# Scharr filters as four fp32 matmuls an image over strips of a grey image re-read from DRAM

**Profile.** The page is one execution under the profiler, slowest core; times in us unless marked ns, Lnnn a source line. Parts: engine busy times, 40 slices in busy tenths (PEclk is TensorE's granted clock), DMA queues, the critical chain, the costliest instruction groups (busy, mean ns, idle before and its releaser), DMA issues.

```text
span 1582.1 us, 35425 instructions
## 1 busy us (share of the span) xinstructions
PE 1536.0 (97%) x12356; PEld 1422.4 (90%) x12356; DVE 1175.7 (74%) x2802; ACT 485.0 (31%) x1636; POOL 398.9 (25%) x359
## 2 busy tenths in 40 slices
PE   4999999999999999999899999999999999999996
PEld 4899999999999999998799999999999999999994
DVE  6576666667666666766788877888878888778875
ACT  3355555555555555545611011000111001110000
POOL 1454444444444444444300000000000000000001
PEclk8999999999999999999799999999999999999998
DMA  6323223222322222222510000000000000000000
GB/s 202 83 74 85 73 77 80 71 66 73 82 72 78 78 72 64 76 63 63 156 48 17 8 7 7 7 0 7 7 7 7 7 0 7 7 7 7 0 8 14
DMA packets 72168, 73.66 MB, mean 47 GB/s; under 512 B 12371, under 2 KB 67257, under 8 KB 72121
## 3 DMA queue, kind: packets, MB, share of 16 engines
q1 hardware_dynamic: 58296, 56.25, 13.6%
q10 hardware_dynamic: 12544, 12.58, 2.6%
q0 software_dynamic: 1280, 4.20, 0.8%
HBM read 26.55 MB, written 4.19 MB: 19 GB/s over the span
## 4 chain that ended last, share of the span: by engine, by line
PE 94%; DVE 2%; issue 1%; ACT 1%; DMA 1%; SPq 1%; POOL 1%; DVEq 0%; ACTq 0%; POOLq 0%
PE bank L1558 33%; PE bank L1175 19%; PE bank L1603 11%; PE bank L1220 8%; PE bank L1261 5%; PE bank L1247 5%; PE bank L1153 5%; PE bank L1231 3%; PE bank L1591 1%; PE bank L1576 1%; PE bank L479 1%; PE bank L1584 0%; PE bank L469 0%; PE bank L1159 0%; PE bank L1568 0%
## 5 line engine op out<-in xcount | busy, mean ns | idle before, releaser
L1558 PE MATMUL bank<-me,mx_hi 128*128 128x384 f32 x2048 | 533.3, 342 | 0.1
L1558 PEld LDWEIGHTS bank<-me,mx_hi 128*128 128x128 f32 x2048 | 370.6, 189 | 21.3 <-DVE part L1441 0.6
L1441 DVE SCALAR_TENSOR_TENSOR part<-bank,share,part 128x384 f32<-128x384 f32 x448 | 276.0, 617 | 111.9 <-PE bank L1558 97.4
L1558 PE MATMUL bank<-me,mx_lo 128*128 128x384 f32 x1024 | 345.2, 337 | 0.0
L703 POOL TENSOR_TENSOR rotated<-own_part,other_part 128x512 f32<-128x512 f32 x128 | 168.2, 1314 | 368.2 <-DVE other_part L953 368.1
L793 ACT ACTIVATE prob<-masked,neg_max 128x128 f32<-128x128 f32 x512 | 198.1, 391 | 58.2 <-DVE neg_max L966 58.2
L1484 DVE SCALAR_TENSOR_TENSOR out_part<-bank,share_n,out_part 128x256 f32<-128x256 f32 x448 | 193.7, 478 | 14.9 <-PE bank L1603 9.6
L1558 PEld LDWEIGHTS bank<-me,mx_lo 128*128 128x128 f32 x1024 | 192.7, 188 | 0.0
L1361 POOL TENSOR_TENSOR work<-out_part 128x512 f32<-128x512 f32 x16 | 20.6, 1284 | 593.6 <-DVE out_part L1484 593.6
L1175 PE MATMUL bank<-x_hi,w_hi 128*128 128x256 f32 x512 | 156.4, 305 | 2.2 <-DVE x_lo L943 2.2
L708 POOL TENSOR_TENSOR prob<-prob,inv_total 128x512 f32<-128x512 f32 x128 | 142.7, 1115 | 37.1 <-DVE inv_total L972 36.6
(11 more groups left out here) (158 smaller groups left out, 2911.2 us busy)
## 6 DMA issues: line engine op xcount, KB each, us to landing
qk<-rotated SPq DMA_DIRECT2D x512, 64.0 KB, 2.0
x_in<-in_x ACTq DMA_DIRECT2D x16, 768.0 KB, 4.8
v_cross<-v SPq DMA_DIRECT2D x128, 64.0 KB, 2.0
out<-work POOLq DMA_DIRECT2D x16, 256.0 KB, 2.6
work<-in_w_moe SPq DMA_DIRECT2D x9, 384.0 KB, 4.0
qk<-in_w_qkv SPq DMA_DIRECT2D x8, 384.0 KB, 5.4
raw<-in_w_moe SPq DMA_DIRECT2D x7, 384.0 KB, 3.4
raw<-in_w_moe_out SPq DMA_DIRECT2D x4, 512.0 KB, 4.0
```

What stands on the lines that cost most here:

```text
L1441: nc.vector.scalar_tensor_tensor(out=(qkv if e == EXPERTS - 1 else part)[:, t, :], in0=src, scalar=by, in1=part[:, t, :], op0=ALU.mult, op ...
L1558: last = nc.tensor.matmul(dst, s[:, ct, t * P:(t + 1) * P], w[:, e, ct, :], start=(n == 0), stop=(n == 3 * CT - 1))
```

**Old kernel.**

- device time, median of 3: 1582.92 us (1582.64 to 1584.45)
- profiled execution: span 1582.1 us
- PE busy: 1536.0 us, 97% of the span
- DVE busy: 1175.7 us, 74%
- ACT busy: 485.0 us, 31%
- POOL busy: 398.9 us, 25%
- chain that ended last: PE 94%; the band matmuls (L1153) 5%
- PE's waits for other engines, 60 to 680 us: 1.9 us in all
- granted TensorE clock: 0.9 of full or more in nearly every slice, 0.8 in the first

**Reference program.**

```python
# x is (16, 3, 256, 256); scharr is (2, 1, 3, 3)
gray = jnp.einsum('bchw,c->bhw', x, (0.2989, 0.587, 0.114))[:, None]
edges = conv_general_dilated(gray, scharr, window_strides=(1, 1), padding='SAME')
h = abs(edges).sum(axis=1) / 2                 # (16, 256, 256): 256 tokens of 256 columns an image
h = h + attention(layernorm(h), w_qkv, w_out)  # 16 heads of 64, window of 64, rotary
h = h + moe_attention(layernorm(h), ...)       # 16 experts of width 128
```

**Change tried.** The grey image is stored to a DRAM tensor `padded` with a border of zeros. Three DMAs an image read it back: partition 36*dx + r of `stack` holds rows r, r + 32, r + 64, ... of the padded image, shifted by dx columns, so that 108 partitions hold all taps of eight strips of 32 rows. One plain fp32 matmul with a 108x64 matrix (two filters, 32 rows each) over 512 columns gives one strip of both tiles. The two matmuls of one half write partitions 0 to 63 and 64 to 127 of one bank. ACT reads the results in eight pieces of 32 partitions. The splits of image and bands, the halo and its DMAs are gone. The two halves run in steps p = 0 and p = 1 of the body, where the filters were in step 2.

```diff
-            for at, gray_part in zip(HALO_AT, (gray_hi, gray_lo, gray_hi)):
-                for k, (p, t) in enumerate(((0, 1), (P - 1, 0))):
-                    ...
-                    eng.dma_start(halo[at + 3 * k:at + 3 * k + 3, k, :].bitcast(F32), shifted)\
-                        .then_inc(halo_loaded, 16)
+        def store_gray(eng, f):
+            eng.wait_ge(gray_done, f + 1)
+            positive(eng, stack_loaded, 16 * TAPS * f)
+            eng.dma_start(padded[1:ROWS + 1, :].rearrange("(t p) c -> p t c", p=P), gray[:, :, :])\
+                .then_inc(gray_stored, 16)
+        def load_stack(eng, f):
+            ...
+            eng.wait_ge(gray_stored, 16 * (f + 1))
+            positive(eng, conv_done, 2 * f)
+            for dx in range(TAPS):
+                strips = bass.AP(tensor=padded.tensor, offset=padded.offset + dx,
+                                 ap=[[COLS + 2, REACH], [STRIP * (COLS + 2), TT * STRIPS], [1, COLS]])
+                eng.dma_start(stack[REACH * dx:REACH * (dx + 1), :, :, :].rearrange("k t s c -> k (t s) c"), strips)\
+                    .then_inc(stack_loaded, 16)
...
             def body(n, edges, load):            # SyncE
                 for g in range(GROUPS):
-                    if edges and g == 0:
-                        load_halo(sp, n + 2)
+                    if load and g == 2:
+                        store_gray(sp, n + 3)
+                    if load and g == 3:
+                        load_stack(sp, n + 3)
                     move_rotated(n + 1, g)
                     move_values(n + 1, g)
...
-            def gray_high(f):                    # ScalarE
-                ...
-                nc.scalar.activation(gray_hi[:, :, :], gray[:, :, :], ACT.Copy).then_inc(gray_hi_done, 1)
-            def edge_size(f, which):
-                ...
-                nc.scalar.activation(abs_e[:, which, :, :], src[:, :].rearrange("p (t c) -> p t c", t=TT),
-                                     ACT.Abs, scale=0.5).then_inc(abs_done, 1)
+            def edge_size(f, half, side):
+                if side == 0:
+                    act.wait_ge(conv_done, 2 * f + half + 1)
+                    if half == 0:
+                        positive(act, h_done, f)
+                strip = 2 * half + side
+                for which in range(2):
+                    at = (2 * side + which) * STRIP
+                    last = nc.scalar.activation(
+                        abs_e[strip * STRIP:(strip + 1) * STRIP, which, :, :],
+                        conv_bank(f, half)[at:at + STRIP, :].rearrange("p (t c) -> p t c", t=TT), ACT.Abs, scale=0.5)
+                if side == 1:
+                    last.then_inc(abs_done, 1)
...
             def body(n, edges, load):
                 for p in range(PAIRS):
-                    if edges and p == 2:
-                        exponent(n, p + 1, range(BLOCKS))
-                        edge_size(n + 2, 0)
-                        edge_size(n + 2, 1)
-                        transposed(n, p)
...
                     else:
                         transposed(n, p)
                         exponent(n, p + 1, range(BLOCKS))
+                    if edges and p == 0:
+                        edge_size(n + 2, 0, 0)
+                    if edges and p == 2:
+                        edge_size(n + 2, 1, 1)
                     if p == 1:
                         values(n + 1, 0)
                     split_o(n, p)
+                    if edges and p == 0:
+                        edge_size(n + 2, 0, 1)
+                    if edges and p == 1:
+                        edge_size(n + 2, 1, 0)
...
-            def gray_low(f):                     # VectorE
-                dve.wait_ge(gray_hi_done, f + 1)
-                nc.vector.tensor_tensor(gray_lo[:, :, :], gray[:, :, :], gray_hi[:, :, :].bitcast(F32),
-                                        ALU.subtract).then_inc(gray_lo_done, 1)
...
-            def convolve(f, values_before):      # TensorE
-                pe.wait_ge(gray_lo_done, f + 1)
-                ...
-                    for dx in range(3):
-                        for w, g in ((band_hi, gray_hi), (band_hi, gray_lo), (band_lo, gray_hi)):
-                            nc.tensor.matmul(dst[:, :], w[:, which, dx, :], g[:, :, dx:dx + COLS], ...)
-                ...
-                for which in range(2):
-                    nc.tensor.matmul((v_bank, misc_bank)[which][:, :], edge_stack[:, which, :], halo[:, :, :], ...)
+            def convolve(f, half):
+                if half == 0:
+                    pe.wait_ge(stack_loaded, 16 * TAPS * (f + 1))
+                    positive(pe, x_lo_done, f)
+                    if isinstance(f, int) and f == 0:
+                        pe.wait_ge(band_ready, 1)
+                elif not (isinstance(f, int) and f < 2):
+                    pe.wait_ge(abs_done, 2 * f + 1)
+                for side in range(2):
+                    rows = slice(2 * STRIP * side, 2 * STRIP * (side + 1))
+                    last = nc.tensor.matmul(conv_bank(f, half)[rows, :], band[:, :, :].rearrange("p f m -> p (f m)"),
+                                            stack[:, :, 2 * half + side, :], start=True, stop=True)
+                last.then_inc(conv_done, 1)
...
-                    if edges and p == 2:
-                        convolve(n + 2, GROUPS * (n + 1) + g)
+                    if edges and p == 0:
+                        convolve(n + 2, 0)
                     project_qk(n + 1, g, part)
...
                     transpose_p(n, p)
-                    project_v(n + 1, g, part, edges and p == 2)
+                    project_v(n + 1, g, part)
+                    if edges and p == 1:
+                        convolve(n + 2, 1)
```

More of the change, by code:

```diff
@@ L36 @@
 GROUP_COLS = 3 * 4 * HEAD_DIM
-HALO_AT = (0, 32, 64)
-HALO_ROWS = HALO_AT[-1] + 6
+STRIP = 32
+STRIPS = P // STRIP
+TAPS = 3
+REACH = STRIP + 4
+STACK_ROWS = TAPS * REACH
 RAW_SLOTS = 5
@@ L74, in shape_constants @@
                     mask[r, b, c] = mask[WINDOW + r, b, c] = 0.0
[L76 to L86, removed]
+    row = np.zeros((STACK_ROWS, TAPS, STRIP), np.float32)
+    for k in range(STACK_ROWS):
+        for dy in range(TAPS):
+            if 0 <= k % REACH - dy < STRIP:
+                row[k, dy, k % REACH - dy] = 1.0
     return {"rope": np.stack([rope_q, rope_k], 1).reshape(P, 2, 3, ROWS), "mask": mask, "row": row,
-            "edge": edge, "identity": np.eye(P, dtype=np.float32),
+            "identity": np.eye(P, dtype=np.float32),
             "numbers": np.tile(np.arange(EXPERTS, dtype=np.float32), (P, 1))}
@@ L105, in reversed_halves, with build @@
     return bass.AP(tensor=ap.tensor, offset=ap.offset + step, ap=[list(part), [-step, two], list(inner)])
-def build(nc, x, scharr, scharr_last, w_qkv, w_out, sim, gates, w_moe, w_moe_out, rope, mask, row, edge, identity, numbers, out):
+def build(nc, x, scharr, w_qkv, w_out, sim, gates, w_moe, w_moe_out, rope, mask, row, identity, numbers, out):
     with ExitStack() as ctx:
@@ L130, in build @@
         rope_t = a("rope_t", [P, 2, 3, ROWS])
[L131 to L139, removed]
+        row_t = a("row_t", [STACK_ROWS, TAPS, STRIP])
+        taps = a("taps", [STACK_ROWS, 2, TAPS])
+        band = a("band", [STACK_ROWS, 2, STRIP])
+        stack = a("stack", [STACK_ROWS, TT, STRIPS, COLS])
         x_in = a("x_in", [P, CHANNELS, TT, COLS])
         gray = a("gray", [P, TT, COLS + 2])
-        gray_hi = a("gray_hi", [P, TT, COLS + 2], F32R)
-        gray_lo = a("gray_lo", [P, TT, COLS + 2], F32R)
-        halo = a("halo", [HALO_ROWS, TT, COLS], F32R)
+        zeros = a("zeros", [REACH, COLS + 2])
+        padded = nc.dram_tensor("padded", [ROWS + REACH - STRIP, COLS + 2], F32).ap()
         abs_e = a("abs_e", [P, 2, TT, COLS])
@@ L163, in build @@
         masked = a("masked", [P, 2, BLOCKS, KEYS])
-        band = masked[:, :, :, :].rearrange("p a b c -> p (a b c)")[:, 0:6 * P]\
-            .rearrange("p (f d m) -> p f d m", f=2, d=3)
         neg_max = a("neg_max", [P, 2, BLOCKS])
@@ L177, in build @@
         v_bank, o_bank, out_bank, misc_bank = bank[4], bank[5], bank[6], bank[7]
-        row_loaded = sem("row_loaded")
         taps_loaded = sem("taps_loaded")
-        band_lo_done = sem("band_lo_done")
         ident_loaded = sem("ident_loaded")
@@ L186, in build @@
         borders_zero = sem("borders_zero")
+        borders_stored = sem("borders_stored")
         band_part = sem("band_part")
@@ L195, in build @@
         gray_done = sem("gray_done")
[L196 to L200, removed]
+        gray_stored = sem("gray_stored")
+        stack_loaded = sem("stack_loaded")
         conv_done = sem("conv_done")
@@ L232, in build @@
         stored = sem("stored")
-        TAPS, CONSTS = 7, 2
+        CONSTS = 2
         CHUNKS = CT * GROUPS + PAIRS // 2
         qk_space = qk[:, :, :, :].rearrange("p a b c -> p (a b c)")
-        HALO_DMAS = 2 * len(HALO_AT)
```

(187 more changed lines are left out.)

**Estimate beforehand.** TensorE was taken to set the first stage's pace: 3.4 us saved an image, 54 us over sixteen, less 8 (5 for ACT's pieces, 3 for the first image), made 46 us, so about 1536 us, range 1524 to 1554.

**Outcome.** New time over old: 1.056, so slower.

The changed kernel took 1671.5 us (median of four runs, 1669.5 to 1673.2) against 1582.78 us for the kernel before, run beside it. The ratio is 1.056, with a 95% interval of 1.0545 to 1.0575: slower by 89 us, where 46 us less were forecast.

The account below looks back on a forecast made before the run.

Parts of the forecast that it names:

- the one that put this wait at nothing in the sum: Sum 54 - 8 = 46 us, with no term for TensorE waiting on re-read strips in each body; slower outcome given 0.04.
- this way to the slower side: First stage: re-read of 864 rows, queued behind rotated-head moves, lands over 4 us late per image; near 1592 us; slower: 0.04.
- the 768 KB load: Measure for image 0's DRAM trip behind the weight loads: 4.8 us for 768 KB, giving some 3 us later.
- A pair of fp32 matmuls: First-stage filters: two overlapping 512-column fp32 matmuls cost about 0.48 us, 0.7 with gaps; an image costs 1.4 us.
- 380 ns: Time read from the earlier profile for one 256-column fp32 matmul, leaving 0.22 us of streaming, twice fp32r's time per column.
- the sixteen small ones in 0.68 us: Sixteen 64-column matmuls of L1247, 32 ns each behind the latency where 58 would be due alone; the evidence for overlap.
- The overlap of two that write different halves of the partitions: Filter matmul pairs writing different partition halves should run overlapped; without overlap the kernel would take about 1550 us.
- ScalarE's eight pieces: ACT reads eight 0.55 us pieces instead of two, adding over 3 us an image; 0.3 us an image allowed, 5 us.
- the forecast 3.1: Gain per first-stage body: 3.4 us saved on an image's filters, against 0.3 us for ACT's pieces.
- The first image: At the start, image 0 goes to DRAM and back behind the weight loads, some 3 us later than before.

**Why the prediction was wrong.**

The forecast was 1536 us; 1671.5 us were measured. The main cause is that the strips, the rows of the grey image read back from DRAM for the filters, came late in every body. The step that failed is the one that put this wait at nothing in the sum, and left it to a slower outcome with 4 chances in 100: it measured 4.5 us in each of thirteen bodies, and 7.0 us with the slower clock behind it. SyncE issues DMAs in the order written, and the re-read stood behind ten others: it was issued 11 us after the store of the grey image and landed 4 to 5 us after TensorE needed it. With the re-read put right behind the store and nothing else changed, the kernel took 1579.98 us, 91.5 us less, and with the re-read left out for the thirteen images from the fourth on 1578.97 us. So not the new matmuls made the kernel slower, and not the bytes as such, but the re-read's place in the queue, with a landing time of 6.9 us behind it.

- *The forecast had this way to the slower side, "lands over 4 us late for each image", and gave a slower outcome 4 chances in 100.* The size of the delay was right, the chance was not, and the forecast names no number for it. The kernel before already showed eight moves of a group taking 5.2 us to issue, one after another, and the diff puts the re-read behind them. In the changed kernel 3.7 us are left from the re-read's issue to TensorE's need of it, less than the 4.8 us of the 768 KB load that the forecast itself used as its measure, and the re-read took 6.9 us to land.
- *The price of that way was put at 1592 us*, which fits 4 us for each of fourteen images on top of 1536. It left out the clock. In the body traced, after 4.2 us without work TensorE's granted clock was 0.50, the 1.2 GHz level, for the next 5.5 us; the filter pair took 1.97 us and not 1.08, twelve projection matmuls 2.86 us and not 1.63, and the four transposes behind them 0.80 and not 0.44: 2.5 us. With the wait of 4.5 us, the mean of thirteen, a late transfer thus cost 7.0 us a body (51.1 us against 44.1 with the early re-read), and thirteen bodies 91 us. The Trainium skill, "TensorE: Matmul & The Clock Gate", section "HAM oscillation — how this bites in real kernels", describes a DMA wait in each tile after which each tile starts at the low clock. This trace agrees: in all thirteen bodies each entry of the pair behind the wait lasts 1.06 us or more, against 0.59 to 0.64 us at full clock.
- *A pair of fp32 matmuls was to cost 0.48 us, 0.7 with its gap.* It takes 1.01 us at full clock. What failed here is the reading of the counts: the profile lists a plain fp32 matmul as two entries, so the "380 ns" of an fp32 matmul of 256 columns was one of two, and the sixteen small ones in 0.68 us were eight. The overlap of two that write different halves of the partitions was forecast rightly: four entries of 512 columns, at 0.43 us of streaming each, would need 1.7 us one after another. That estimate rests on matmuls of the second stage with 128 columns of weights, whose four entries of 256 columns took 1.02 us, as long as the pair with twice the columns; a pair that writes the same half was not tried. The Trainium skill, "FP8 and Floating Point Precision", section "TensorE Precision Notes", has true FP32 as four passes through the array; the rows agree, with two entries of twice the time a column of fp32r. The filters of an image cost 1.0 us in one place and 1.2 in the other, 2.2 us against 1.4 forecast and 4.8 before, 0.8 us more an image than forecast.
- *ScalarE's eight pieces were to cost 5 us, 0.3 us an image.* With two pieces in their place, one of them ahead of the split of the attention output, the kernel with the early re-read ran 12.5 us faster, 0.56 us in each body, 7.3 us in all, and the rest at the start. The matmuls' 0.8 us more than forecast and the pieces' 0.56 us in place of 0.3 make up 1.1 of the 1.2 us by which the gain of a body, 1.94 us, fell short of the forecast 3.1.
- *The first image was to cost 3 us.* The start lost far more. The grey image was stored from 9.5 us on, the re-read could be issued only at 14.4 us, when the store had landed, and itself landed at 22.4 us: 12.9 us for the trip. So the first filters began at 22.4 us and not at 14.3; eight pieces of 0.59 us in a row followed them. In the changed kernel the first scores came at 63.8 us and not at 52.9, 11 us late, and behind the wait of 13.8 us for the strips of the third image the third scores came at 88.0 us and not at 64.1, 24 us late. This is why the kernel with the early re-read, whose body is 1.94 us shorter than the one before (44.10 against 46.04 us, 25 us in thirteen), gains only 3 us in all. What each cause is worth in these 24 us is only partly shown: two pieces brought the first scores 7 us forward, while reading the strips of the third image back sooner, which cut the wait from 13.7 to about 7 us, gained 1.7 us, as TensorE then waited 5 us more for the softmax; putting the last weights ahead of the second image's store gained 1.4 us: it took away a load of 9.8 us behind the second image's re-read, but that image's strips then came 4.3 us late. Both gains lie within the intervals. That the first image's trip through DRAM and its later layer norm make up the rest is argued from the chain of waits, not tried.

The sum then closes. Against the forecast, the kernel with the early re-read lacks 44 us: in the bodies 25 us were gained and not 40 (3.1 us in each of thirteen), and at the start some 24 us were lost where a gain of 6 us was forecast (3.1 us for each of three images, less 3), together 45 us. The late strips add 91 us.

**What to carry to other kernels.**

When a change adds a DMA to a queue that is already used, write down three times from the trace before: when its data are ready, when the instructions ahead of it in program order have been issued, and when its reader comes to it; a transfer that depends only on early data belongs ahead of ones that wait for late data, unless what then stands behind it is needed sooner. Price a stall of TensorE of some microseconds with the matmuls after it at the lower clock. Count entries against the program's own count before taking a row's mean as the price of one operation.

**What the runs showed of the hardware.**

A re-read of 0.86 MB an image beside the moves cost nothing measurable once it was issued early: 1579.98 us with it, 1578.97 us without it in thirteen images. It took 6.9 to 9.3 us to land where TensorE waited for it in the changed kernel. Not free at the start: a weight load of 256 KB behind it took 9.8 us, and 5 us or less once it was issued ahead. A move of the rotated heads holds SyncE's queue for 0.65 us (eight in 5.16 us), so issuing, not landing (2.1 us each, overlapped), set how long the queue was blocked. An activation over 32 partitions and 512 columns took 0.59 us, as long as one over 128 partitions, so a layout in strips of 32 rows multiplied ScalarE's time for reading these results by four. Two fp32 matmuls with 64 columns of weights each, writing different halves of the partitions, ran at 1.01 us together for 512 columns, an estimated 0.6 of what their four entries would take one after another (0.43 us each).
